# An eight-layer transformer in one launch: transposed attention values and a bf16 band in the third feed-forward, a padded projection in the second attention, entry norms inside first layers, contiguous scores for the expert choice

**Profile.** The page is one execution under the profiler, slowest core; times in us unless marked ns, Lnnn a source line. Parts: engine busy times, 40 slices in busy tenths (PEclk is TensorE's granted clock), DMA queues, the critical chain, the costliest instruction groups (busy, mean ns, idle before and its releaser), DMA issues.

```text
span 6505.9 us, 103238 instructions
## 1 busy us (share of the span) xinstructions
PE 4478.3 (69%) x43660; PEld 3358.1 (52%) x43660; DVE 3330.1 (51%) x8382; ACT 1948.3 (30%) x4164; POOL 1066.8 (16%) x784
## 2 busy tenths in 40 slices
PE   3756565655888888883655656657777787777388
PEld 3545444444655556552544545445544555546377
DVE  7575767524444444447255464554454444544423
ACT  2222222221333333230233232324443344433122
POOL 3030303032011111001600000010111101110334
PEclk6555555567888888785766566668888888888599
DMA  9000000032000000001300000000000000000155
GB/s 252 1 1 1 1 1 1 1 115 75 1 1 1 1 1 1 1 1 32 61 1 1 2 1 2 2 2 1 1 1 1 1 1 1 1 1 1 56 145 142
DMA packets 140751, 148.69 MB, mean 23 GB/s; under 512 B 7792, under 2 KB 127986, under 8 KB 139776
## 3 DMA queue, kind: packets, MB, share of 16 engines
q1 hardware_dynamic: 118880, 124.04, 6.6%
q0 software_dynamic: 21408, 18.05, 1.6%
HBM read 83.21 MB, written 59.76 MB: 22 GB/s over the span
## 4 chain that ended last, share of the span: by engine, by line
PE 50%; DVE 33%; ACT 8%; issue 4%; POOL 2%; DMA 1%; another core or an unknown queue 1%; SPq 0%; DVEq 0%; POOLq 0%; ACTq 0%
DVE weights L1210 3%; PE banks_lane L420 3%; PE banks_lane L3088 3%; PE banks_lane L3059 2%; DVE work L1210 2%; PE banks_lane L3574 2%; PE banks_lane L2992 2%; PE banks_lane L1819 2%; PE banks_lane L3076 2%; ACT work L3153 2%; PE banks_lane L3063 2%; PE banks_lane L3041 2%; PE banks_lane L1805 1%; PE banks_lane L933 1%; PE banks_lane L1804 1%
## 5 line engine op out<-in xcount | busy, mean ns | idle before, releaser
L420 PE MATMUL banks_lane<-constants,work 128*128 128x128 f32 x920 | 190.4, 355 | 412.9 <-DVE work L406 159.8
L420 PE MATMUL banks_lane<-constants,weights 128*128 128x128 f32 x612 | 128.0, 352 | 449.9 <-DVE weights L406 142.1
L400 POOL TENSOR_TENSOR weights<-weights,constants 128x4 f32<-128x4 f32 x80 | 82.7, 1033 | 1945.4 <-DVE weights L395 1945.4
L420 PEld LDWEIGHTS banks_lane<-constants,work 128*128 128x128 f32 x920 | 146.2, 185 | 478.6 <-DVE work L406 135.8
L420 PEld LDWEIGHTS banks_lane<-constants,weights 128*128 128x128 f32 x612 | 93.6, 181 | 475.8 <-issue 192.7
L3153 ACT ACTIVATE work<-banks_lane,weights 128x192 f32<-128x192 f32 (+1 forms) x512 | 248.0, 495 | 290.1 <-DVE weights L3235 290.1
L400 POOL TENSOR_TENSOR work<-work,constants 128x4 f32<-128x4 f32 x72 | 73.3, 1018 | 1274.7 <-DVE work L395 1274.7
L3243 POOL TENSOR_TENSOR weights<-weights,constants 128x16 f32<-128x16 f32 x64 | 185.3, 2896 | 527.5 <-DVE weights L3166 527.5
L3231 DVE TENSOR_REDUCE weights<-banks_lane 128x2 f32<-128x384 f32 (+1 forms) x256 | 122.4, 520 | 257.2 <-PE banks_lane L3063 257.2
L3088 PE MATMUL banks_lane<-work 128*128 128x64 f32 x1792 | 232.8, 287 | 9.1 <-ACT work L3114 9.1
L3088 PEld LDWEIGHTS banks_lane<-work 128*128 128x128 f32 x1792 | 224.1, 204 | 18.4 <-ACT work L3114 12.0
(11 more groups left out here) (809 smaller groups left out, 11774.5 us busy)
## 6 DMA issues: line engine op xcount, KB each, us to landing
work<-experts_dram_l_ffn SPq DMA_DIRECT2D x39, 964.0 KB
room_l_ffn<-work SPq DMA_DIRECT2D x30, 1188.0 KB, 14.0
work<-experts_dram_l_ffn SPq DMA_DIRECT2D x23, 512.0 KB
weights<-weights_dram SPq DMA_DIRECT2D x1, 4833.5 KB, 14.6
work<-room_l_ffn SPq DMA_DIRECT2D x36, 132.0 KB, 3.2
weights<-weights_dram SPq DMA_DIRECT2D x1, 4112.0 KB, 12.3
weights<-room_l_ffn SPq DMA_DIRECT2D x26, 132.0 KB, 4.3
weights<-weights_dram SPq DMA_DIRECT2D x1, 3378.0 KB, 11.1
```

What stands on the lines that cost most here:

```text
L400: pool.tensor_tensor(n.rstd, n.rstd, c("neghalf", cols=(0, n.rstd.shape[1])), ALU.pow).then_inc(*u.pool.step(name))
L420: done = pe.transpose(bank[0:rows, t * P:(t + 1) * P], block, c("ident"))
```

**Starting point.**

| what | value |
|---|---|
| measured time, median of 3 | 6494.34 us |
| the profiled execution's own time / its span | 6507.19 us / 6505.9 us |
| busy: PE, PEld, DVE, ACT, POOL | 69%, 52%, 51%, 30%, 16% |
| chain that ended last, by engine | PE 50%, DVE 33%, ACT 8%, issue 4% |
| layers of the second attention | 1600 to 2946 us (after its entry norms, from 1517 us) |
| final add of Y to X there | one DVE instruction, 4.425 us |
| search for the expert thresholds | 13 rounds, 3010 to 3064 us; its reduction takes 1.523 us a round |
| entry norms of the third feed-forward | 8 units, 4310.6 to 4333.9 us |
| layers of the third feed-forward | two units of one layer every 201 us, last end at 5953.5 us |
| attention steps of one such pair of units | about 4818 to 4913 us, 8 steps in each lane |
| final add of Y to X there | one DVE instruction, 4.426 us |

**Computes.**

```python
# second attention (L1_attn): 4 layers, 8 heads of 16; heads 0-3 local, heads 4-7 linear
out = concatenate([local_attn(q[:, :4], k[:, :4], v[:, :4]),
                   causal_linear_attn(q[:, 4:], k[:, 4:], v[:, 4:])], axis=1)
x = x + (out.reshape(b, t, 128) @ Wo + bo)
x = x + (gelu(layer_norm(x) @ W1 + b1) @ W2 + b2)

# second feed-forward (L1_ffn): each of 8 experts keeps its 512 highest of 4096 scores
scores = (tanh(xf @ gate_w.T) + 1.0) * 0.5
vals, idx = jax.lax.top_k(scores.T, k)

# third "feed-forward" (L2_ffn): 2 layers, 8 heads of 64, window of 64 keys back
q, k = rotary_xpos(l2norm(q) * qs, l2norm(k) * ksc)
sim = where((i < j) | (i > j + 64) | (j == -1), -finfo.max, einsum('bhwid,bhwjd->bhwij', q * 8, k))
o = einsum('bhwij,bhwjd->bhwid', softmax(sim), v)          # then reshape to (b, n, 512)
x = x + o @ wo
x = x + (a * gelu(g)) @ w2 + b2                            # a, g = split(layernorm(shift(x)) @ w1 + b1)

# between the sublayers
def _layernorm(x): return (x - mean(x)) / sqrt(var(x) + 1e-5)
```

**Change tried.**

1. Third feed-forward. The band mask is copied once to bf16 beside a bf16 identity, and the mask product uses both. The probabilities are divided by their sums on VectorE before they are turned, so the turning waits for this product. The values are now the stationary operand (64 columns) and the turned probabilities the moving one (128 columns); the result comes out already transposed, two heads in the two halves of the partitions, and ScalarE copies it. The division of the result rows and the transposes of the rows are gone.
2. Second attention. The weights of the linear heads' output projection get 64 zero rows, and the linear heads' transposed output is used with all 128 partitions (the lower ones zero). The copy of the inverses through the identity becomes a transpose.
3. Both stages. `Enter` runs alone only for units 0 and 1; the norms of units 2 to 7 are issued inside layer 0 of the unit two places ahead. The add of Y to X is done unit by unit at the end of the last layer, without a meeting of the engines.
4. Expert choice. A second copy of the scores, with the 32 row tiles innermost, feeds the threshold search, so its reduction reads contiguous data.

```diff
-MASKS = [("ident", P), ("first", 4 * P), ("later", 4 * P), ("turned", 3 * P)]
+MASKS = [("ident", P), ("first", 4 * P), ("later", 4 * P), ("turned", 3 * P), ("band", 192)]
...
+        dve.tensor_copy(self("band"), c("band")).then_inc(*u.dve.step())
...
# class L1Attn
-            made = pe.matmul(b[0][:, cols_of(t)], m.qm[:, cols_of(t)], c("ident"))
+            made = pe.transpose(b[0][:, cols_of(t)], m.qm[:, cols_of(t)], c("ident"))
...
             pe.matmul(b[3][:, cols_of(t)], m.oT[:, cols_of(t)], self.w(u, "o_local"), start=True, stop=False)
-            made = pe.matmul(b[3][:, cols_of(t)], m.linT[0:L1_ATTN_HALF, cols_of(t)], self.w(u, "o_linear"), start=False,
-                             stop=True)
+            made = pe.matmul(b[3][:, cols_of(t)], m.linT[:, cols_of(t)], self.w(u, "o_linear"), start=False, stop=True)
...
# both stages: class Enter, and the first and last layers
+    def following(self, u):
+        return self.units[u.b + LANES] if u.stage[1] == 0 and u.b + LANES < BATCH else None
...
-    in_two_lanes(Enter(run.c, X, Y, [m.norm for m in lanes]), run, units_of(run, ["l1_enter"]))
+    enter = Enter(run, "l1_enter", X, Y, [m.norm for m in lanes])
+    in_two_lanes(enter, run, enter.units[0:LANES])
...
+        if u.stage[1] == L1_ATTN_LAYERS - 1:
+            x = self.X[:, u.rows, :]
+            dve.wait_ge(*u.dve.last())
+            dve.tensor_tensor(x, x, y, ALU.add).then_inc(*u.dve.step())
...
-    run.meet_all()
-    leave_dve(run.dve, whole, X, Y)
...
# class L1Choice
-                dve.tensor_tensor(self.flags[:, k], scores, per_tile(self.cand[:, k, :], L1_FFN_ALL), ALU.is_ge).then_inc(*u.dve.step())
+                at = slice(k * EXPERTS, (k + 1) * EXPERTS)
+                dve.tensor_tensor(self.flags[:, at, :], scores, over(self.cand[:, at], L1_FFN_ALL), ALU.is_ge).then_inc(*u.dve.step())
...
-            dve.tensor_reduce(self.part, self.flags.rearrange("p k t e -> p k e t"), AX, ALU.add).then_inc(*u.dve.step(f"counted{n}"))
+            dve.tensor_reduce(self.part, self.flags, AX, ALU.add).then_inc(*u.dve.step(f"counted{n}"))
...
# class L2Ffn, pe
-            pe.wait_ge(*u.act.at(f"probs{t}_{group}"))
+            pe.wait_ge(*u.dve.at(f"weights{t}_{group}"))
             self.turn_pe(pe, u, t, group, n)
...
             if group == 1:
-                pe.wait_ge(*u.dve.at(f"row{t}_1"))
-                for j in range(L2_FFN_PAIRS):
-                    made = pe.transpose(b[3][:, cols_of(j)], m.row[:, cols_of(j)], c("ident"))
-                made.then_inc(*u.pe.step(f"oT{t}"))
-                yield f"out rows{t}"
-                pe.wait_ge(*u.act.at(f"oT{t}"))
+                pe.wait_ge(*u.act.at(f"oT{t}_1"))
...
# scores_pe
-            pe.matmul(both[side], c("ident"), per_tile(c("band", cols=(lo, L2_FFN_SPAN)), 2), start=True, stop=False)
+            pe.matmul(both[side], self.masks("ident"), per_tile(self.masks("band")[:, lo:L2_FFN_SPAN], 2), start=True, stop=False)
...
# turn_pe
-            pe.wait_ge(*u.dve.at(f"row{pt}_{pg}"))
+            pe.wait_ge(*u.act.at(f"oT{pt}_{pg}"))
...
# values_pe
-        for hh in range(4):
-            at = (4 * group + hh) * L2_FFN_HD
+        for j in range(2):
             for side in sides:
-                made = pe.matmul(u.banks[2][:, hh * L2_FFN_HD:(hh + 1) * L2_FFN_HD], m.turned[n % 2][:, 4 * side + hh, :],
-                                 m.v[:, t - 1 + side, at:at + L2_FFN_HD], start=side == sides[0], stop=side == 1)
+                for half in range(2):
+                    hh = 2 * j + half
+                    at, rows = (4 * group + hh) * L2_FFN_HD, slice(half * L2_FFN_HD, (half + 1) * L2_FFN_HD)
+                    made = pe.matmul(u.banks[2][rows, cols_of(j)], m.v[:, t - 1 + side, at:at + L2_FFN_HD],
+                                     m.turned[n % 2][:, 4 * side + hh, :], start=side == sides[0], stop=side == 1)
...
# act
             yield f"turn{t}_{group}"
+            act.wait_ge(*u.pe.at(f"values{t}_{group}"))
+            act.copy(m.oT[:, 2 * group * P:2 * (group + 1) * P], b[2][:, 0:2 * P]).then_inc(*u.act.step(f"oT{t}_{group}"))
             yield f"values{t}_{group}"
             if group == 1:
-                act.wait_ge(*u.pe.at(f"oT{t}"))
-                act.copy(m.oT, b[3][:, :]).then_inc(*u.act.step(f"oT{t}"))
-                yield f"out rows{t}"
...
# dve
             yield f"turn{t}_{group}"
-            these = slice(4 * group, 4 * group + 4)
-            dve.wait_ge(*u.act.at(f"probs{t}_{group}"))
-            dve.reciprocal(m.inv[:, t, these], m.sums[:, t, these]).then_inc(*u.dve.step())
-            dve.wait_ge(*u.pe.at(f"values{t}_{group}"))
-            dve.wait_ge(*u.dve.last())
-            dve.tensor_tensor(heads64(m.row)[:, these, :], heads64(b[2][:, 0:4 * L2_FFN_HD]), over(m.inv[:, t, these], L2_FFN_HD),
-                              ALU.mult).then_inc(*u.dve.step(f"row{t}_{group}"))
+            if following and n == 2:
+                self.enter.rows_dve(dve, following)
+            if n + 1 < len(L2_FFN_STEPS):
+                self.weights_dve(dve, u, *L2_FFN_STEPS[n + 1], n + 1)
             yield f"values{t}_{group}"
...
+    def weights_dve(self, dve, u, t, group, n):
+        m, lo, these = self.lanes[u.lane], self.keys_of(t)[1], slice(4 * group, 4 * group + 4)
+        dve.wait_ge(*u.act.at(f"probs{t}_{group}"))
+        dve.reciprocal(m.inv[:, t, these], m.sums[:, t, these]).then_inc(*u.dve.step())
+        dve.wait_ge(*u.dve.last())
+        probs = m.probs[n % 2][:, :, L2_FFN_BACK + lo:2 * P]
+        dve.tensor_tensor(probs, probs, over(m.inv[:, t, these], L2_FFN_SPAN - lo), ALU.mult).then_inc(
+            *u.dve.step(f"weights{t}_{group}"))
```

More of the change, by code:

```diff
@@ L1643, with __init__ @@
 class Enter:
-    def __init__(self, c, X, Y, norms):
-        self.c, self.X, self.Y, self.norms = c, X, Y, norms
+    def __init__(self, run, name, X, Y, norms):
+        self.c, self.X, self.Y, self.norms, self.units = run.c, X, Y, norms, units_of(run, [name])
     def pe(self, pe, u):
@@ L1657, in dve, with pool, stats_dve, root_pool @@
     def dve(self, dve, u):
+        self.stats_dve(dve, u)
+        yield "stats"
+        self.rows_dve(dve, u)
+        yield "rows"
+    def pool(self, pool, u):
+        self.root_pool(pool, u)
+        yield "stats"
+        yield "rows"
+    def stats_dve(self, dve, u):
         norm_stats(dve, u, self.X[:, u.rows, :], self.norms[u.lane], LN_EPS, "shifted")
-        yield "stats"
+    def root_pool(self, pool, u):
+        norm_root(pool, u, self.c, self.norms[u.lane], "shifted", "root")
+    def rows_dve(self, dve, u):
         norm_rows(dve, u, self.X[:, u.rows, :], self.Y[:, u.rows, :], self.norms[u.lane], "root", "rows")
         dve.wait_ge(*u.dve.last())
[L1662 to L1671, removed]
+    def following(self, u):
+        return self.units[u.b + LANES] if u.stage[1] == 0 and u.b + LANES < BATCH else None
 L1_ATTN_LAYERS, L1_ATTN_HEADS, L1_ATTN_HD = 4, 8, 16
@@ L1698, in layout_l1_attn @@
                ("qkv", np.concatenate([w["Wq"][n][:, L1_ATTN_HALF:], w["Wk"][n][:, L1_ATTN_HALF:], w["Wv"][n]], axis=1)),
-               ("o_local", padded(w["Wo"][n].T).T), ("o_linear", w["Wo"][n][L1_ATTN_HALF:]), ("up", w["W1"][n])]
+               ("o_local", padded(w["Wo"][n].T).T), ("o_linear", np.concatenate([w["Wo"][n][L1_ATTN_HALF:], np.zeros((P - L1_ATTN_HALF, P), np.float32)])), ("up", w["W1"][n])]
         one += [(f"down{f}", w["W2"][n][f * P:(f + 1) * P]) for f in range(L1_ATTN_FF)]
@@ L1727, with __init__ @@
 class L1Attn:
-    def __init__(self, run, w, arena, Y, lanes):
-        self.c, self.masks, self.weights, self.Y, self.lanes = run.c, run.masks, w, Y, lanes
+    def __init__(self, run, w, X, Y, lanes, enter):
+        self.c, self.masks, self.weights, self.X, self.Y, self.lanes, self.enter = run.c, run.masks, w, X, Y, lanes, enter
     def w(self, u, name, cols=None, rows=None):
@@ L1740, in start_dve @@
             dve.memset(m.early, 0.0).then_inc(*u.dve.step())
-            dve.memset(m.linT[:, 0:L1_ATTN_BUCKET], 0.0).then_inc(*u.dve.step())
+            dve.memset(m.linT, 0.0).then_inc(*u.dve.step())
             for top in m.top:
@@ L1956, in dve @@
         dve.tensor_tensor(m.q16, m.q16, over(m.most, L1_ATTN_HD), ALU.subtract).then_inc(*u.dve.step("centred"))
+        following = self.enter.following(u)
+        if following:
+            self.enter.stats_dve(dve, following)
         yield "project"
@@ L1968, in dve @@
             dve.tensor_tensor(m.qm[:, cols], m.qT[:, cols], b[0][:, 0:2 * P], ALU.add).then_inc(*u.dve.step(f"qm{r}"))
+            if r == 0 and following:
+                self.enter.rows_dve(dve, following)
             yield f"top{r}"
@@ L2045, in pool @@
         yield "features"
+        following = self.enter.following(u)
+        if following:
+            self.enter.root_pool(pool, following)
         yield "project"
@@ L2065, in stage_l1_attn @@
     lanes = [L1AttnLane(arena) for _ in range(LANES)]
```

(69 more changed lines are left out.)

9 lines of the change are left out of this document (4 added, 5 removed).

**Outcome.** The edit saved 3.5% of the run time.

The changed kernel takes 6269.25 us (median of 4, 6265.61 to 6280.34); the kernel before, on the same chip, 6500.86 us (6486.61 to 6510.59). The ratio is 0.9647, with a 95% interval of 0.9631 to 0.9664: 231.6 us less.

What follows compares the result with a forecast made beforehand. The prediction took TensorE to bound both attention stages. It summed 170 (third feed-forward), 95 (second attention), 35 (edges) and 7 (choice) to 307 us saved, so 6187 us, range 6090 to 6290.

Steps and rivals of the forecast that it cites:

- third feed-forward's attention: Third feed-forward: two lanes go from 11.9 to about 9.2 us per pair of steps; 2.7 us by 64 pairs, 170 us.
- second attention's products: Second attention: padding saves 2.3 us or more and the transpose 0.9 us, by 32 unit-layers: 105 us, 95 counted.
- Second attention's projection: Second attention: 16 projection products take 5.84 us because alternating heights break the stream; padding saves 2.3 us or more.
- The transpose for the inverses: Second attention: the transpose saves 0.9 us in each of 32 unit-layers.
- Third feed-forward, the work: Per step: value products about 1.0 us, band about 0.4, VectorE's new product 1.0; TensorE loses about 2.1 of 5.6 us.
- Third feed-forward, what the work is worth: A pair of steps takes 9.2 instead of 11.9 us, ScalarE and VectorE about as limiting as TensorE; 170 us saved.
- Edges: Both stages: entry norms of six units, 17 us each stage, and two 4.4 us adds, less woven norms' cost: 35 us.
- Choice: Expert choice: 13 reductions each 0.5 us shorter, 7 us.
- The way to slower: Third feed-forward: TensorE granted less than 0.86 and lanes waiting for VectorE's product eat the gain, 6520 us; chance of slower 0.03.

**Why the prediction was right, and where it was not.**

The prediction was 6187 us, 6090 to 6290, faster with a chance of 0.94. The direction held and the time, 6269.25 us, lies in the range; the gain is 232 us, where 307 were summed. Of the four terms, one was far too large: what the third feed-forward's attention gains, 170 us forecast and 110 measured.

The main cause of the measured outcome is TensorE time taken out of two attention stages in which TensorE set the pace. Two parts carry it. In the third feed-forward, putting back both the float32 band and the old value products cost 123 us (ratio 0.9836 against 0.9647 for the changed kernel) and brought the attention part of a pair of units back from 85.0 to 100.3 us; with the old value products in place, the bf16 band alone took 12.2 us off TensorE and 11.5 us off the part. In the second attention, taking the zero rows out of the output projection cost 90 us (ratio 0.9786); its loads took 74 us longer over the stage and the layers 86. The edges (entry norms woven into the first layer, the add of Y unit by unit) make 25 us (ratio 0.9686 with both undone), and the expert choice, which no run undid, 7.5 us by its rounds in the trace.

The four terms by the traces before and after: third feed-forward's attention 110 us (pairs of units every 187.7 instead of 201.4 us, eight pairs) of 170; second attention's products 93 us (every 80.8 instead of 86.6 us in its last three layers, taken for all 16 pairs) of 95; the edges what is left of the 96 and 128 us by which the two stages shrank, 21 us, of 35; between the two stages, where the expert choice is, 11 us of 7.

Point by point:

- Second attention's projection, priced through the 0.365 us of a product that alternates between 128 and 64 rows against 0.22 us in a stream, 2.3 us a unit-layer: right. The 16 products went from 5.84 to 3.41 us, and with the 64 rows back every change of height left a gap of 0.22 us in the loads. The Trainium skill, TensorEngine Tiling (Array Packing), section Key Properties, says that switching the tiling mode drains TensorE. The gaps are in line with it if a 64-row product runs in another mode than a 128-row one, which the trace does not name.
- The transpose for the inverses, 0.9 us a unit-layer in the same sum: its size was right (1.78 us for 8 products, 0.87 for 4 transposes) and its worth does not show. With the padding undone and the transpose kept, pairs of units followed each other every 87.3 us in the last three layers, against 86.6 before the change. The granted clock of the layers was 0.80 against 0.82; whether that took the gain is open. The two savings by 32 give 102 us and not the 105 of the prediction; 95 were counted.
- Third feed-forward, the work: close. Band products 0.49 us (0.4 forecast, 1.46 before), value products 0.85 us (1.0 forecast, 1.87 before), VectorE's product 0.96 us (1.0). That products with 64 stationary columns stream faster was argued from 32-column products of the second attention, 0.036 us each; they take 0.053 us each. The Trainium skill, TensorEngine Tiling (Array Packing), section Performance Considerations, names this swap of stationary and streaming operand for 64 free columns and gives 2x column tiling for it; the 1.87 and 0.85 us, a factor of 2.2, are near it. Over a whole attention part TensorE's busy time fell by 25.1 us, 1.6 us for each of 16 steps, and not by the 2.1 forecast: the steps of a unit's first tile have half the value products, and the granted clock was lower. How the difference divides was not measured.
- Third feed-forward, what the work is worth: this step failed. The forecast took a pair of steps to last about as long as the busiest engines need, 9.2 us, that is 2.7 us less by 64 pairs of steps, 170 us. Measured over the whole attention part, an eighth of it went from 12.5 to 10.6 us, 1.9 us less; with the rest of a pair of units grown a little, 110 us are left for the eight pairs. No engine is saturated in the part after the change (TensorE 62.6, VectorE 49.7, ScalarE 45.9 of 85.0 us). By TensorE's waits the lanes run at the pace of a chain: scores, maxima on VectorE, four exponentials on ScalarE, the new division on VectorE, turning, copies, values. The largest of these waits, 9.2 us in sum over a part, is for the division. With the division left out and nothing else changed the kernel took 6186.8 us and the part 74.3 us, 10.7 us less. That is 1.3 us a pair of steps, or 83 us of the kernel's time by the ratio, for an instruction that the change itself put in the path: more than the 60 us by which the attention fell short of the forecast. Some of it came with a higher clock (0.91 against 0.86), so the wait's own share is not known.
- Edges, 35 us forecast: with all eight units normalised first and Y added in one instruction the kernel took 25 us more by the ratio, 37 by the medians; the traces before and after leave 21. The woven norms are not free in the second attention: its first layer took 255 us with them and 239 without. The sign is clear, the size is not. Choice, 7 us forecast: 7.5 by its own rounds.
- The way to slower, less clock and longer waits in the third feed-forward: both came, in part. The granted clock of an attention part fell from 0.93 to 0.86 and TensorE's idle time rose from 12.5 to 22.4 us. They took a part of the gain and not all of it. How much of the 85.0 us is due to the clock alone was not measured.

The time lies in the range because the range went 103 us above the forecast, enough for the 60 us missing in the attention, and not because every term was right.

**What to carry to other kernels.**

When an engine at the limit is relieved by half a step, the next limit need not be the next busiest engine: here none was busy for more than 77% of the stretch. Lay out the chain of one lane, add the new instruction at its full length, and expect parts that relieve the same engine to be worth less together than the sum of what each is worth alone (11.6 and 10.8 us of an attention part alone, in the mean of eight, and 15.4 together). Where small products alternate between heights and their engine sets the pace, as here, try padding with zeros to one height, even though the padded rows do no work. Price a division where it stands in the chain, and not by how busy its engine is.

**What the runs showed of the hardware.**

- A change between 128 and 64 rows left 0.22 us without loads each time (a pair of products every 0.73 us, every 0.43 us without the change), at the same granted clock of 0.50, the 1.2 GHz level.
- Sixteen float32 products with 64 stationary and 128 moving columns, placed alternately in the two halves of the partitions, loaded in 0.85 us; sixteen with 128 stationary and 64 moving columns in 1.87 us, though both do the same arithmetic, and both at a granted clock of 1.00, the 2.4 GHz level.
- The granted clock moved both ways with the same change. In the second attention's layers it rose from 0.82 to 0.87 when the gaps between the products went, and was 0.80 with the gaps back. In the third feed-forward's attention it fell from 0.93 to between 0.84 and 0.86 when TensorE had less to do, and was 0.88 to 0.94 with either part undone and 0.93 with both. TensorE's busy share alone does not order these: with the division left out the clock was 0.91 while TensorE was busy for 79% of a part, with the value products back 0.88 at 86% in the parts without woven norms. What else sets it, no run separates. Over the whole kernel it was 0.728 before and after.
